# Degree sums in one block, the first mix finished slice by slice, and the last W_V product behind it

## The chip, the cores and the metric

The kernel runs on the 8 cores of one Trainium2 chip. The metric is the device time of one execution in microseconds, taken at the slowest core. Each core computes 8 of the 64 slices of x; the similarity graph, which needs all of x, is computed by every core for itself, and no data passes between the cores.

## What is computed

```python
# layer 1: x is (64, 128, 512); xn = transpose(x, (2, 0, 1))
x_norm = xn / max(norm(xn, axis=-1), 1e-12)
mean_sim = einsum('nbl,mbl->nm', x_norm, x_norm) / B        # 512 x 512
A = mean_sim where column is in the row's top 153 (self excluded), else 0
deg = A.sum(axis=0)
dinv = where(deg > 0, rsqrt(deg), 0)
An = dinv[:, None] * A * dinv[None, :]
out = einsum('sd,sbl->dbl', An, xn @ weight) + bias
x = layernorm(x + transpose(out, (1, 2, 0)))
# layer 2, per slice: causal kernels from W_lang and W_grav, values from W_V and W_O
K = w_l * K_l + (1 - w_l) * K_g                             # 128 x 128 per slice
x = layernorm(x + (K @ (x @ W_V.T)) @ W_O.T)
```

## The kernel before

The 8 slices of a core are two groups of four. The program is written out by hand for each engine, and what stands in an engine's list runs in that order; semaphores tie the engines. There is no scheduler.

**Similarity** (until about 130 us on core 5). All of x streams through, and TensorE sums 512 x 512 similarities in banks 4 to 7.

**Graph and weights** (`graph_and_weights`). VectorE finds the 153 largest entries of each row: it counts against thresholds, takes what lies above (`take_above`), then two rounds of MAX and MATCH_REPLACE (`next_eights`, `take_eight`), with `past` (L873) saying which of the eights are wanted. `keep_taken` writes the four 128-row tiles of the graph into `w_rows` and counts `graph_ready`. Meanwhile TensorE works through `PRODUCTS` (L85): the products of W_lang (`ml`) and W_grav (`mg`) with themselves, the product of W_V and W_O (`vo`, four tiles, "W_V product 0 to 3" in what follows), x times the adjacency weight for the first four slices (`xw`) and for the second four (`next`). A product goes to one of banks 4 to 7; ScalarE copies it out (`read_product`, L718), GpSimd splits it into a high and a low float32r half (L785, L788) and counts `product_split`.

`degrees(k)` (L599) multiplies graph tile k by a column of ones: four products into the four columns of bank 0. `DEGREES_AFTER` (L91) puts block k behind `next` k. VectorE forms 1/deg from the sums (L943 to L948), ScalarE takes the root (L754) and scales the graph by it into high halves (L757, `graph_hi`), VectorE makes the low halves (L953, `graph_lo`). `GRAPH_BEFORE` says ahead of which product ScalarE does this.

The **first mix** (L647) multiplies the four `xw` slices by the graph, one bank a slice (0 to 3). For each of four graph tiles t there are 8 products with the high half (L652, L653) and 4 with the low half (L661). Ahead of the last four, ones times `diag` (L658) spreads dinv over all partitions; ScalarE copies it into `column` (L761). The semaphore `mixed` counts finished slices.

**Layers** (`layers`). VectorE multiplies each finished slice by `column` (`scale_mix`, L1418), adds bias and x (L1428), takes statistics (L1444, L1447); ScalarE takes the deviation (L1246), VectorE its inverse (`inverse`, L1454, L1456), ScalarE writes the normalised slice (L1259). TensorE's list `TENSOR_ORDER` goes on with the second mix's slices 0 and 1, the transposes of the normalised slices 0 and 1 (`h_t`, L1138), mix slice 2, transposes 2 and 3, mix slice 3, then the products of ml with the slices (`t_l`). Second mix slice n uses bank 4 + n; VectorE (`ht_low`, L1462) must have split all four transposed slices before `t_l` starts.

## Time and profile before

| | us |
|---|---|
| median of 3 runs | 284.29 (284.19 to 284.3) |
| the profiled execution | 283.84 |
| its span on the slowest core (core 5) | 282.0 |
| spans of all cores | 281.0 to 282.0 |
| TensorE matmul busy, core 5 | 269.2 |
| VectorE busy | 223.7 |
| ScalarE busy | 155.1 |
| GpSimd busy | 52.7 |

The span runs from the first to the last instruction of a core; the execution's own time has 1.84 us around it. In the names of the rows, PE is TensorE, PEld its weight load, DVE VectorE, ACT ScalarE, POOL GpSimd. A float32 product appears as two passes, so "x8" is four products of that type; a float32r product is one. Matmuls are pipelined: the distance between two starts is what one costs, and its shown duration is longer.

### The profile page before, as it was taken

The page shows a single profiled execution, that of the slowest core. Times are in us where ns is not written, and L with a number is a line of the kernel's source. Part 1 is how long each engine was busy: PE and PEld are TensorE (multiplying, and loading weights), DVE is VectorE, ACT ScalarE, POOL GpSimd, SP SyncE. Part 2 cuts the span into 40 slices and gives each one's busy share as a digit, 9 for nine tenths or more (in the row PEclk, how much of TensorE's full clock was granted, in tenths as well). Part 3 has the DMA queues.
Part 4 walks back from the last instruction along what each step waited for, and adds up shares of the span by engine and source line. Part 5 has one row for each costly group of instructions (what it writes and reads, how often), then busy time and mean ns, then how long its engine had stood idle before and what let it go on. Part 6 is the DMA issues. An engine that isn't in the chain of part 4 may idle for free.

```text
span 282.0 us, 4153 instructions; the slowest of 8 cores (281.0 to 282.0 us)
## 1 busy us (share of the span) xinstructions
PE 269.2 (95%) x1534; PEld 227.1 (81%) x1534; DVE 223.7 (79%) x401; ACT 155.1 (55%) x265; POOL 52.7 (19%) x72
## 2 busy tenths in 40 slices
PE   8999989999999999999999999978999999999991
PEld 4777778889889889888888998757888987987860
DVE  0799999999999997996999833186977274697984
ACT  3675965914443822697992563025456233737864
POOL 4000000000000000004986955500000110221310
PEclk9999999999999999999999999997999999999998
DMA  6999980434599100004100000032000000000033
GB/s 178 318 326 318 316 322 13 163 137 156 186 334 315 65 0 0 0 2 101 51 2 1 3 0 0 2 82 68 0 0 2 0 0 2 1 1 0 29 122 149
DMA packets 7318, 26.56 MB, mean 94 GB/s; under 512 B 1024, under 2 KB 1152, under 8 KB 6144
## 3 DMA queue, kind: packets, MB, share of 16 engines
q1 hardware_dynamic: 7296, 26.28, 28.7%
q8 instruction: 12, 0.20, 0.3%
q14 instruction: 10, 0.08, 0.1%
HBM read 24.18 MB, written 2.10 MB: 93 GB/s over the span
## 4 chain that ended last, share of the span: by engine, by line
PE 78%; DVE 13%; ACT 4%; issue 3%; ACTq 0%; DVEq 0%
PE bank L444 19%; PE bank L451 10%; PE bank L1119 8%; PE bank L1120 8%; PE bank L1121 8%; PE bank L630 4%; PE bank L427 3%; PE bank L625 3%; DVE xn L377 3%; DVE sq L286 2%; PE bank L448 2%; PE bank L478 2%; DVE stats L1444 2%; PE bank L435 1%; ACT signs L706 1%
## 5 line engine op out<-in xcount | busy, mean ns | idle before, releaser
L444 PE MATMUL bank<-xn_lo,xn_hi 128*128 128x512 f32 x256 | 94.9, 401 | 1.0 <-DVE xn_lo L383 0.9
L451 PE MATMUL bank<-xn_hi 128*128 128x256 f32 x256 | 71.8, 281 | 0.0
L444 PEld LDWEIGHTS bank<-xn_lo,xn_hi 128*128 128x128 f32 x256 | 48.2, 188 | 9.4 <-DVE xn_lo L383 1.5
L451 PEld LDWEIGHTS bank<-xn_hi 128*128 128x128 f32 x256 | 48.2, 188 | 2.7
L324 ACT ACTIVATE xn_hi<-xn 128x1024 fp32r<-128x1024 f32 (+1 forms) x33 | 33.5, 1030 | 26.0 <-DVE xn L377 25.6
L377 DVE TENSOR_TENSOR xn<-x_ring,bank 128x1024 f32<-128x1024 f32 (+1 forms) x33 | 38.6, 1185 | 2.9 <-PE bank L435 2.9
L383 DVE TENSOR_TENSOR xn_lo<-xn,xn_hi 128x1024 fp32r<-128x1024 f32 (+1 forms) x33 | 38.9, 1188 | 0.0
L309 ACT ACTIVATE sq<-x_ring 128x2048 f32<-128x2048 f32 (+2 forms) x18 | 30.5, 1716 | 2.4 <-DMA x_ring<-in_x 2.4
L286 DVE TENSOR_TENSOR sq<-sq 128x512 f32<-128x512 f32 (+2 forms) x25 | 31.5, 1263 | 0.0
L769 POOL TENSOR_TENSOR vo_low<-raw_v,v_high 128x512 fp32r<-128x512 f32 x4 | 5.1, 1275 | 126.1 <-ACT v_high L673 126.1
L732 ACT ACTIVATE full<-bank 128x512 f32<-128x512 f32 (+3 forms) x26 | 11.3, 458 | 14.5 <-PE bank L630 7.2
L448 PE MATMUL bank<-xn_hi 128*128 128x256 f32 x64 | 17.9, 280 | 0.0
L638 PE MATMUL bank<-four_parts 128*128 128x512 f32 (+3 forms) x96 | 16.2, 324 | 0.8 <-ACT full L732 0.8
L638 PEld LDWEIGHTS bank<-four_parts 128*128 128x128 f32 x96 | 14.2, 189 | 2.3 <-ACT full L732 1.5
L1469 DVE TENSOR_TENSOR t_lo<-bank,t_hi 128x512 fp32r<-128x512 f32 x16 | 10.7, 682 | 6.5 <-ACT t_hi L1270 6.5
L317 ACT ACTIVATE root<-bank 128x32 f32<-128x32 f32 (+3 forms) x12 | 2.3, 189 | 24.4 <-PE bank L427 24.3
L1270 ACT ACTIVATE t_hi<-bank 128x512 fp32r<-128x512 f32 x16 | 9.3, 593 | 10.2 <-PE bank L1121 10.1
L478 PE MATMUL bank<-idle_tile 128*128 128x512 bf16 x44 | 12.1, 417 | 1.3 <-DVE idle_tile L386 1.3
L1418 DVE TENSOR_TENSOR w_rows<-bank,column 128x512 f32<-128x512 f32 x8 | 5.2, 687 | 10.0 <-ACT column L761 10.0
L1246 ACT ACTIVATE sd<-moments,eps 128x1 f32<-128x1 f32 x16 | 4.7, 295 | 15.2 <-DVE moments L1447 15.0
L427 PEld LDWEIGHTS bank<-rows,sq 128*128 128x128 f32 x96 | 11.7, 191 | 1.4 <-DVE sq L286 1.0
L448 PEld LDWEIGHTS bank<-xn_hi 128*128 128x128 f32 x64 | 12.2, 191 | 0.0
(269 smaller groups left out, 594.1 us busy)
## 6 DMA issues: line engine op xcount, KB each, us to landing
x_ring<-in_x SPq DMA_DIRECT2D x6, 2048.0 KB, 12.6
x_ring<-in_x SPq DMA_DIRECT2D x3, 1024.0 KB, 11.7
x_sb<-in_x_own SPq DMA_DIRECT2D x8, 256.0 KB, 6.7
out<-raw_o SPq DMA_DIRECT2D x8, 256.0 KB, 2.1
raw_l<-in_L_gnn_W_lang SPq DMA_DIRECT2D x1, 1024.0 KB, 13.1
raw_g<-in_L_gnn_W_grav SPq DMA_DIRECT2D x1, 1024.0 KB, 15.7
raw_v<-in_L_gnn_W_V SPq DMA_DIRECT2D x1, 1024.0 KB, 15.3
raw_o<-in_L_gnn_W_O SPq DMA_DIRECT2D x1, 1024.0 KB, 18.8
```

The costliest lines, as they stand in the source:

```text
L286: engine.tensor_tensor(sq[:, k % 2, 0:half, :], sq[:, k % 2, 0:half, :], sq[:, k % 2, half:2 * half, :], ALU.add).then_inc(done, 1)
L309: nc.scalar.activation(sq[:, k % 2, first:last, :], x_ring[:, ring_rows(FIRST_ROW[k] + first, last - first), :], ACT.Square).then_inc(squa ...
L324: nc.scalar.activation(xn_hi[:, slots(u), :], xn[:, slots(u), :], ACT.Copy).then_inc(hi_ready, 1)
L377: nc.vector.tensor_tensor(xn[:, slots(u), :], x_ring[:, ring_rows(FIRST_SLICE[u], UNITS[u]), :], norm_bank(k)[:, None, :].to_broadcast([P, ...
L383: nc.vector.tensor_tensor(xn_lo[:, slots(u), :], xn[:, slots(u), :], xn_hi[:, slots(u), :].bitcast(F32), ALU.subtract).then_inc(lo_ready, 1)
L444: nc.tensor.matmul(banks[t][:], left, xn_lo[:, s, :], start=start, stop=stop and t > 0, skip_group_check=True)
L448: nc.tensor.matmul(banks[0][:, a * P:(b + 1) * P], left, xn_hi[:, s, a * P:(b + 1) * P], start=False, stop=stop, skip_group_check=True)
L451: return nc.tensor.matmul(hh(banks, t).rearrange("p (m n) -> p m n", n=P), left, blocks[:, a:b + 1:b - a, :], start=start and t in (0, 2), ...
L638: last = nc.tensor.matmul(target, parts[a][:, k, tile_cols(t)], parts[b][:, k, 0:width(kind, t)], start=(k == 0 and n_pass == 0), stop=(k ...
L1119: nc.tensor.matmul(out_ap, lh, rh, start=first, stop=False)
L1120: nc.tensor.matmul(out_ap, lh, rl, start=False, stop=False)
L1121: return nc.tensor.matmul(out_ap, ll, rh, start=False, stop=last)
```

## The change

1. A degree product multiplies by 64 columns of ones and writes 64 equal columns; VectorE reads every 64th. Block 0 stays behind `next` 0, blocks 1 to 3 all follow `next` 1.
2. ScalarE scales the graph ahead of reading `next` 2.
3. The mix's first three tiles are as before. Ahead of the fourth comes the dinv product, then the fourth tile slice by slice, three products a slice, each counting `mixed`. W_V product 3 comes behind the mix. The second mix's slice 2, which uses the same bank 6, waits until product 3 is split.
4. ScalarE copies `column` ahead of reading product 3.
5. VectorE computes `past` behind the first round's four MAX, and does `scale_mix` of each slice right ahead of that slice's residual.

```diff
--- before.py
+++ after.py
@@ -86,9 +86,11 @@
             + [("xw", b) for b in range(GROUP)] + [("vo", 2)] + [("next", b) for b in range(GROUP)] + [("vo", 3)])
 FULL_SLOTS = 4
 HIGHS_FIRST = 6
+SAME = 64
 
 HIGH_ON_POOL = ("ml", "vo", "xw")
-DEGREES_AFTER, GRAPH_BEFORE = tuple(("next", b) for b in range(GROUP)), ("vo", 3)
+DEGREES_AFTER = {("next", 0): (0,), ("next", 1): (1, 2, 3)}
+GRAPH_BEFORE, AFTER_MIX = ("next", 2), ("vo", 3)
 READ_BEFORE_COUNT = ((0,), (1,), (2,))
 
 
@@ -539,6 +541,8 @@
         w_parts = weight_parts(four_parts)
         scal = c["scal"]
         degree_bank = banks[0]
+
+        degree_sums = degree_bank[:, 0:NT * SAME:SAME]
         ident4 = c["ident"][:, None, :].to_broadcast([P, NT, P])
 
         turned, sim_ready = sem("turned"), sem("sim_ready")
@@ -600,12 +604,14 @@
 
                 pe.wait_ge(graph_ready, k + 1)
                 for t in range(NT):
-                    last = nc.tensor.matmul(degree_bank[:, t:t + 1], graph[:, k, tile_cols(t)], c["ones"][:, 0:1],
+                    last = nc.tensor.matmul(degree_bank[:, t * SAME:(t + 1) * SAME], graph[:, k, tile_cols(t)],
+                                            c["ones"][:, 0:SAME],
                                             start=(k == 0 and t == 0), stop=(k == NT - 1), skip_group_check=True)
                 if k == NT - 1:
                     last.then_inc(degrees_ready, 1)
 
-            for n, (kind, t) in enumerate(PRODUCTS):
+            def product(n):
+                kind, t = PRODUCTS[n]
                 bank = product_bank(n)
                 free_product_bank(pe, n)
                 if kind == "bad":
@@ -614,7 +620,7 @@
                         last = nc.tensor.matmul(bank[:, 0:1], c["ones"][:], bad_sum[:, i:i + 1], start=(i == 0),
                                                 stop=(i == 1))
                     last.then_inc(bad_summed, 1)
-                    continue
+                    return
                 if (kind, t) == ("next", 0):
                     pe.wait_ge(next_in, 16 * GROUP)
                 if kind == "xw":
@@ -641,27 +647,38 @@
                         if (n, k) == (0, 1):
                             turn()
                 last.then_inc(product_ready, 1)
-                if (kind, t) in DEGREES_AFTER:
-                    degrees(DEGREES_AFTER.index((kind, t)))
-
-            for t in range(NT):
+
+            for n, (kind, t) in enumerate(PRODUCTS):
+                if (kind, t) == AFTER_MIX:
+                    continue
+                product(n)
+                for k in DEGREES_AFTER.get((kind, t), ()):
+                    degrees(k)
+
+            def spread_dinv():
+                free_product_bank(pe, dinv_at)
+                pe.wait_ge(diag_ready, 1)
+                nc.tensor.matmul(dinv_bank[:], c["ones"][:], diag[:], start=True, stop=True).then_inc(dinv_spread, 1)
+
+            pe.wait_ge(product_split, products_until("xw", GROUP - 1))
+            for t in range(NT - 1):
                 pe.wait_ge(graph_hi_ready, t + 1)
-                if t == 0:
-                    pe.wait_ge(product_split, products_until("xw", GROUP - 1))
                 for b in range(GROUP):
                     nc.tensor.matmul(banks[b][:], xw_hi[:, b, t, :], graph_hi[:, t, :], start=(t == 0), stop=False)
                     nc.tensor.matmul(banks[b][:], xw_lo[:, b, t, :], graph_hi[:, t, :], start=False, stop=False)
                 pe.wait_ge(graph_split, t + 1)
-                if t == NT - 1:
-                    free_product_bank(pe, dinv_at)
-                    pe.wait_ge(diag_ready, 1)
-                    nc.tensor.matmul(dinv_bank[:], c["ones"][:], diag[:], start=True, stop=True
-                                     ).then_inc(dinv_spread, 1)
                 for b in range(GROUP):
-                    last = nc.tensor.matmul(banks[b][:], xw_hi[:, b, t, :], graph_lo[:, t, :], start=False,
-                                            stop=(t == NT - 1))
-                    if t == NT - 1:
-                        last.then_inc(shared["mixed"], 1)
+                    nc.tensor.matmul(banks[b][:], xw_hi[:, b, t, :], graph_lo[:, t, :], start=False, stop=False)
+
+            spread_dinv()
+            t = NT - 1
+            pe.wait_ge(graph_split, NT)
+            for b in range(GROUP):
+                nc.tensor.matmul(banks[b][:], xw_hi[:, b, t, :], graph_hi[:, t, :], start=False, stop=False)
+                nc.tensor.matmul(banks[b][:], xw_lo[:, b, t, :], graph_hi[:, t, :], start=False, stop=False)
+                nc.tensor.matmul(banks[b][:], xw_hi[:, b, t, :], graph_lo[:, t, :], start=False, stop=True
+                                 ).then_inc(shared["mixed"], 1)
+            product(PRODUCTS.index(AFTER_MIX))
 
         @block.scalar
         def _(act):
@@ -756,9 +773,10 @@
                     for k in range(NT):
                         nc.scalar.activation(graph_hi[:, k, :], graph[:, k, 0:N], ACT.Copy, scale=deg[:, 2, k:k + 1]
                                              ).then_inc(graph_hi_ready, 1)
+                if PRODUCTS[n] == AFTER_MIX:
+                    act.wait_ge(dinv_spread, 1)
+                    nc.scalar.activation(kept["column"][:], dinv_bank[:], ACT.Copy).then_inc(shared["column_ready"], 1)
                 read_product(n)
-            act.wait_ge(dinv_spread, 1)
-            nc.scalar.activation(kept["column"][:], dinv_bank[:], ACT.Copy).then_inc(shared["column_ready"], 1)
 
         @block.gpsimd
         def _(pool):
@@ -870,10 +888,6 @@
                     take_above(t - 1)
             dve.wait_ge(above_ready, NT)
 
-            nc.vector.scalar_tensor_tensor(out=past[:], in0=count[:, :, None].to_broadcast([P, NT, 8 * FAST_ROUNDS]),
-                                           scalar=-1.0, in1=c["rank"][:, None, :].to_broadcast([P, NT, 8 * FAST_ROUNDS]),
-                                           op0=ALU.mult, op1=ALU.is_le).then_inc(past_ready, 1)
-
             nc.vector.tensor_scalar(outside[:, 0, :], count[:], float(TOPK), None, ALU.is_gt, ALU.add,
                                     accum_out=bad_sum[:, 0:1]).then_inc(bad_ready, 1)
             nc.vector.tensor_scalar(outside[:, 1, :], count[:], float(TOPK - 8 * FAST_ROUNDS), None, ALU.is_lt, ALU.add,
@@ -903,6 +917,10 @@
                                                op0=ALU.is_equal, op1=ALU.mult).then_inc(graph_ready, 1)
 
             next_eights(0)
+
+            nc.vector.scalar_tensor_tensor(out=past[:], in0=count[:, :, None].to_broadcast([P, NT, 8 * FAST_ROUNDS]),
+                                           scalar=-1.0, in1=c["rank"][:, None, :].to_broadcast([P, NT, 8 * FAST_ROUNDS]),
+                                           op0=ALU.mult, op1=ALU.is_le).then_inc(past_ready, 1)
             drop_unwanted(0)
             dve.wait_ge(bad_summed, 1)
             nc.vector.tensor_copy(any_bad[:], bad_bank[:, 0:1]).then_inc(bad_known, 1)
@@ -940,12 +958,12 @@
 
 
             dve.wait_ge(degrees_ready, 1)
-            nc.vector.tensor_scalar(deg[:, 0, :], degree_bank[:, 0:NT], 1.2e-38, None, ALU.max
+            nc.vector.tensor_scalar(deg[:, 0, :], degree_sums, 1.2e-38, None, ALU.max
                                     ).then_inc(degree_step, 1)
             dve.wait_ge(degree_step, 1)
             nc.vector.reciprocal(deg[:, 1, :], deg[:, 0, :]).then_inc(degree_step, 1)
             dve.wait_ge(degree_step, 2)
-            nc.vector.scalar_tensor_tensor(out=deg[:, 1, :], in0=degree_bank[:, 0:NT], scalar=0.0, in1=deg[:, 1, :],
+            nc.vector.scalar_tensor_tensor(out=deg[:, 1, :], in0=degree_sums, scalar=0.0, in1=deg[:, 1, :],
                                            op0=ALU.is_gt, op1=ALU.mult).then_inc(degree_step, 1)
             dve.wait_ge(degree_root, 1)
             for k in range(NT):
@@ -1126,6 +1144,9 @@
                 if b == 0:
                     pe.wait_ge(shared["column_ready"], 1)
                 pe.wait_ge(shared["product_split"], products_until("next", b))
+                if b == 2:
+
+                    pe.wait_ge(shared["product_split"], products_until(*PRODUCTS[-1]))
                 for t in range(NT):
                     last = split_product(bank[:], (next_parts[0][:, b, t, :], next_parts[1][:, b, t, :]),
                                          (graph[0][:, t, :], graph[1][:, t, :]), t == 0, t == NT - 1)
@@ -1574,13 +1595,15 @@
                 nc.vector.tensor_tensor(flat(kt_lo), own_bank(g, 1)[:], f32(flat(kt_hi)), ALU.subtract
                                         ).then_inc(kt_split, 1)
 
-            for b in range(GROUP):
-                scale_mix(0, b)
+            scale_mix(0, 0)
             residual(0, 0, 0)
+            scale_mix(0, 1)
             residual(0, 0, 1)
             inverse(0, 0, 0)
+            scale_mix(0, 2)
             residual(0, 0, 2)
             inverse(0, 0, 1)
+            scale_mix(0, 3)
             residual(0, 0, 3)
             inverse(0, 0, 2)
             inverse(0, 0, 3)
```

How TensorE's list changes between W_V product 2 and the mix. Before (`x_next` times `adj_sb` is `next`, ones with `w_rows` is a degree block, `o_high,v_high` opens product 3):

```order
L625 MATMUL bank6<-adj_sb,x_next 128x128 x4
L603 MATMUL bank0<-ones,w_rows 128x1 x4
L625 MATMUL bank7<-adj_sb,x_next 128x128 x4
L603 MATMUL bank0<-ones,w_rows 128x1 x4
L625 MATMUL bank4<-adj_sb,x_next 128x128 x4
L603 MATMUL bank0<-ones,w_rows 128x1 x4
L625 MATMUL bank5<-adj_sb,x_next 128x128 x4
L603 MATMUL bank0<-ones,w_rows 128x1 x4
L630 MATMUL bank6<-o_high,v_high 128x512
```

and in the change:

```order
L631 MATMUL bank6<-adj_sb,x_next 128x128 x4
L607 MATMUL bank0<-ones,w_rows 128x64 x4
L631 MATMUL bank7<-adj_sb,x_next 128x128 x4
L607 MATMUL bank0<-ones,w_rows 128x64 x12
L631 MATMUL bank4<-adj_sb,x_next 128x128 x4
L631 MATMUL bank5<-adj_sb,x_next 128x128 x4
L667 MATMUL bank0<-four_parts 128x512
L668 MATMUL bank0<-four_parts 128x512
```

The three last degree blocks have moved ahead of `next` 2 and 3, and product 3 has gone from this place: the mix (`bank0<-four_parts`) follows at once. Its 12 rows now stand behind the last slice of the mix.

ScalarE's list around `column`, before (`deg` and the `four_parts` rows behind it scale the graph, the `full` row behind them reads product 3, `sd` is the first deviation):

```order
L732 ACTIVATE full<-bank 128x512 [waits product_split,product_ready]
L734 ACTIVATE t_hi<-bank 128x512
L754 ACTIVATE deg<-deg 128x4 [waits degree_step]
L757 ACTIVATE four_parts<-w_rows,deg 128x512 [waits degree_root]
L757 ACTIVATE four_parts<-w_rows,deg 128x512 x3
L732 ACTIVATE full<-bank 128x512 [waits product_split,product_ready]
L761 ACTIVATE column<-bank 128x512 [waits dinv_spread]
L1242 UNCONDITIONAL_BRANCH
L1246 ACTIVATE sd<-moments,eps 128x1 [waits moments_ready] x2
L1259 ACTIVATE raw_g<-w_rows,sd 128x512 [waits ln_ready]
```

and in the change:

```order
L771 ACTIVATE deg<-deg 128x4 [waits degree_step]
L774 ACTIVATE four_parts<-w_rows,deg 128x512 [waits degree_root]
L774 ACTIVATE four_parts<-w_rows,deg 128x512 x3
L749 ACTIVATE full<-bank 128x512 [waits product_split,product_ready]
L751 ACTIVATE t_hi<-bank 128x512
L749 ACTIVATE full<-bank 128x512 [waits product_split,product_ready]
L751 ACTIVATE t_hi<-bank 128x512
L778 ACTIVATE column<-bank 128x512 [waits dinv_spread]
L749 ACTIVATE full<-bank 128x512 [waits product_split,product_ready]
L1263 UNCONDITIONAL_BRANCH
L1267 ACTIVATE sd<-moments,eps 128x1 [waits moments_ready] x2
L1280 ACTIVATE raw_g<-w_rows,sd 128x512 [waits ln_ready]
```

The graph's scaling has moved ahead of the reads of `next` 2 and 3, and `column` ahead of the read of product 3; that read now stands directly before the first deviation.

VectorE's list at the start of the layers, before (`bank,column` is `scale_mix`):

```order
L1418 TENSOR_TENSOR w_rows<-bank,column 128x512 [waits mixed,column_ready]
L1418 TENSOR_TENSOR w_rows<-bank,column 128x512 [waits mixed] x3
L1428 SCALAR_TENSOR_TENSOR w_rows<-w_rows,bias_sb,x_sb 128x512 [waits xb_in0,read_mix]
L1444 BN_STATS stats<-w_rows 128x6 [waits x_added]
L1447 BN_AGGR moments<-stats 128x2 [waits stats_ready]
L1428 SCALAR_TENSOR_TENSOR w_rows<-w_rows,bias_sb,x_sb 128x512 [waits xb_in1,read_mix]
L1444 BN_STATS stats<-w_rows 128x6 [waits x_added]
L1447 BN_AGGR moments<-stats 128x2 [waits stats_ready]
```

and in the change:

```order
L1439 TENSOR_TENSOR w_rows<-bank,column 128x512 [waits mixed,column_ready]
L1449 SCALAR_TENSOR_TENSOR w_rows<-w_rows,bias_sb,x_sb 128x512 [waits xb_in0,read_mix]
L1465 BN_STATS stats<-w_rows 128x6 [waits x_added]
L1468 BN_AGGR moments<-stats 128x2 [waits stats_ready]
L1439 TENSOR_TENSOR w_rows<-bank,column 128x512 [waits mixed]
L1449 SCALAR_TENSOR_TENSOR w_rows<-w_rows,bias_sb,x_sb 128x512 [waits xb_in1,read_mix]
L1465 BN_STATS stats<-w_rows 128x6 [waits x_added]
L1468 BN_AGGR moments<-stats 128x2 [waits stats_ready]
L1475 RECIPROCAL sd<-sd 128x1 [waits sd_ready]
L1477 SCALAR_TENSOR_TENSOR sd<-moments,sd 128x1 [waits inverse_ready]
```

The scaling of slices 1, 2 and 3 has moved from ahead of the first residual to between the residuals; the first `inverse` now stands behind two scalings instead of four.

## Rows read from the trace of the kernel before

**Rows 1.** The page: its fourth part, the chain that ended last, by engine.
```profile
PE 78%; DVE 13%; ACT 4%; issue 3%; ACTq 0%; DVEq 0%
```

**Rows 2.** The cores: span and mean granted TensorE clock.
```profile
core 1: 281.9 us, clock 0.997
...
core 5: 282.0 us, clock 0.991
```

**Rows 3.** Windows of core 5: us, busy time by engine, then PEclk, DMA share, GB/s.
```profile
160.00:170.00 10.00, 10.00 (x78) 9.48 (x77) 5.22 (x13) 6.64 (x13) 6.30 (x7) 1.00 0.01 2
...
192.00:196.00 4.00, 4.00 (x12) 3.16 (x12) 3.15 (x9) 2.72 (x5) 0.00 (x0) 0.59 0.23 66
```

**Rows 4.** Waits of PE, core 5, 150 to 282 us: total, times, longest.
```profile
PE bank L1138 <- ACT raw_g L1259: 3.0, 2, 1.7
```

**Rows 5.** Timeline of PE, core 5, 160 to 171 us: start, duration, then the instructions.
```profile
162.13 1.14 PE L625 MATMUL bank<-adj_sb,x_next 128*128 128x128 f32 x8
...
163.10 0.95 PE L603 MATMUL bank<-ones,w_rows 128*128 128x1 f32 x8
...
163.91 1.14 PE L625 MATMUL bank<-adj_sb,x_next 128*128 128x128 f32 x8
...
167.49 0.47 PE L630 MATMUL bank<-o_high,v_high 128*128 128x512 f32 x1
...
170.35 0.40 PE L652 MATMUL bank<-four_parts 128*128 128x512 f32 x1
```

**Rows 6.** The same, core 5, 180 to 200 us.
```profile
180.37 1.02 PE L658 MATMUL bank<-diag,ones 128*128 128x512 f32 x2
...
187.45 0.39 PE L1121 MATMUL bank<-four_parts,t_hi 128*128 128x512 f32 x1
...
196.24 1.04 PE L1138 MATMUL bank<-ident,raw_g 128*128 128x128 f32 x8
...
199.86 0.39 PE L1119 MATMUL bank<-ht_hi,ml_hi 128*128 128x512 f32 x1
```

**Rows 7.** The same, core 1.
```profile
188.91 0.39 PE L1121 MATMUL bank<-four_parts,t_hi 128*128 128x512 f32 x1
...
199.75 0.39 PE L1119 MATMUL bank<-ht_hi,ml_hi 128*128 128x512 f32 x1
```

**Rows 8.** Timeline of ACT, core 5.
```profile
168.51 2.57 ACT L757 ACTIVATE four_parts<-w_rows,deg 128x512 fp32r<-128x512 f32 x4
...
181.43 0.60 ACT L761 ACTIVATE column<-bank 128x512 f32<-128x512 f32 x1 [6.26 <-PE bank L658]
...
187.94 0.29 ACT L1246 ACTIVATE sd<-moments,eps 128x1 f32<-128x1 f32 x1 [1.39 <-DVE moments L1447]
...
188.18 0.81 ACT L1259 ACTIVATE raw_g<-w_rows,sd 128x512 f32<-128x512 f32 x1
```

**Rows 9.** Timeline of DVE, core 5.
```profile
182.06 2.49 DVE L1418 TENSOR_TENSOR w_rows<-bank,column 128x512 f32<-128x512 f32 x4 [9.96 <-ACT column L761]
...
184.46 0.74 DVE L1428 SCALAR_TENSOR_TENSOR w_rows<-w_rows,bias_sb,x_sb 128x512 f32<-128x512 f32 x1
...
186.13 0.75 DVE L1428 SCALAR_TENSOR_TENSOR w_rows<-w_rows,bias_sb,x_sb 128x512 f32<-128x512 f32 x1
...
198.71 0.74 DVE L1428 SCALAR_TENSOR_TENSOR w_rows<-w_rows,bias_sb,x_sb 128x512 f32<-128x512 f32 x1
```

**Rows 10.** Timeline of POOL, core 5: both halves of the last W_V product's split.
```profile
178.21 0.61 POOL L785 CAST vo_hi<-full 128x512 fp32r<-128x512 f32 x1
...
178.91 1.31 POOL L788 TENSOR_TENSOR vo_lo<-full,vo_hi 128x512 fp32r<-128x512 f32 x1
```

**Rows 11.** Timeline of POOL, then of DVE, core 5, 269 to 271 us.
```profile
269.80 1.30 POOL L1390 TENSOR_TENSOR ml_lo<-w_rows,ml_hi 128x512 fp32r<-128x512 f32 x1 [2.78 <-ACT ml_hi L1286]
...
269.46 0.16 DVE L1456 SCALAR_TENSOR_TENSOR sd<-moments,sd 128x1 f32<-128x1 f32 x1
...
270.14 0.98 DVE L1456 SCALAR_TENSOR_TENSOR sd<-moments,sd 128x1 f32<-128x1 f32 x1
```

## Prediction

> **What bounds the kernel now.** I read the page's chain first. TensorE holds 78% of it [rows 1], so a microsecond off TensorE's own waits is a microsecond off the run, and one off another engine counts only where TensorE waits for it. The waits of TensorE come second: from 150 us to the end almost all of its idle time is one item, the transposes of the normalised slices (L1138), which waited twice, 3.0 us in all, for ScalarE's normalisation [rows 4]. The timeline around it comes third. On core 5 the last matmul of the second mix's second slice starts at 187.45, and t_l, the next long run, starts at 199.86 [rows 6]: 12.41 us. What lies between, packed, is 7.47: the pair of transposed slices from 196.24 with the mix of one slice behind it takes 199.86 - 196.24 = 3.62 [rows 6], there are two such groups, and 0.23 goes for the matmul itself. So 4.94 us are lost there on core 5.
>
> **The cores differ, and the slowest counts.** Core 1 has 199.75 - 188.91 = 10.84 for the same work [rows 7], a loss of 3.37. The 1.57 between the cores is clock: core 5's window from 192 to 196 shows a granted clock of 0.59, which mixes 1.2 with 2.4 GHz, after the engine stood idle [rows 3]. Core 1 ends 0.1 us ahead of core 5 [rows 2] because it came to this place later. Only core 5 has this stretch; the other seven cores lose what core 1 loses.
>
> **Why TensorE waits.** After the first mix everything goes through VectorE. It starts at 182.06, when ScalarE's `column` (181.43) is there [rows 8, 9], scales four slices in a row, and only then makes the first residual (184.46). The change starts that chain earlier and gives TensorE other work in the meantime.
>
> **Degree sums.** All times from here on are core 5's. A `next` product and a degree block together take 163.91 - 162.13 = 1.78 us, 16 passes at 0.111, and the two blocks start 0.97 and 0.81 apart [rows 5]. A pass that moves 128 columns and one that moves a single column so cost the same within 0.02, since each loads a 128 x 128 float32 weight. I price the 64 columns at nothing; the bounds are 0, and 4 x (0.97 - 0.81) = 0.64 us if 64 columns cost the whole difference. The columns are hidden by the weight load; were that cover gone, the upper bound is the price. The three last blocks come before `next` 2 and 3 instead of between them, so the sums are ready 1.7 us earlier: 48 passes of the 64 (16 x 0.111 = 1.78 less). VectorE's three small steps and ScalarE's scaling of the graph (168.51, four tiles in 2.57 [rows 8]) move with them: the first high tile is ready at about 168.51 - 1.7 + 0.65 + 0.14 = 167.6. TensorE has its `next` products behind it at 167.49, where W_V product 3 now starts [rows 5]. **Cost: 0.1 us**, between 0 and 0.4; every later tile takes TensorE 2.7 us and ScalarE 0.65.
>
> **VectorE's `past`** moves behind the four MAX operations. Its reader waits for both anyway, and the sum of them is unchanged: 0, between -0.1 and +0.1. The matmul that reads the count of bad rows isn't kept waiting by it now.
>
> **Product 3 behind the mix.** It took 170.35 - 167.49 = 2.86 [rows 5] and takes the same behind it: the sum on TensorE is unchanged. The mix starts 2.75 earlier. Three tiles are 36 matmuls; 44 took 180.37 - 170.35 = 10.02 [rows 5, 6], so 8.20 for 36, and the dinv product starts at 167.6 + 8.2 = 175.8. `column` follows 1.06 later (180.37 to 181.43) and VectorE another 0.63: **177.5 instead of 182.06**. The first slice of the mix is complete at about the same time, being only three matmuls behind dinv. GpSimd's `diag` comes 1.9 us earlier as well and is ready some 4 us ahead of need. The four splits of `next` follow it in its queue, and they end at about 176.
>
> **VectorE slice by slice.** One scaling alone takes 2.49 - 3 x 0.60 = 0.69 (four end in 2.49, the next operation starts 2.40 on), one residual with its statistics 186.13 - 184.46 = 1.67 [rows 9]: 2.36 a slice. Two slices are done at 182.2. Here the change adds a wait. ScalarE reads product 3 before it takes the first deviation, and that product ends at 182.5: TensorE's sum is the same, so the second slice of the second mix still has its last matmul at 187.55, and 24 matmuls of 0.228 lie before its end. ScalarE is through by 183.0, the deviation takes 0.29 [rows 8], and slice 0 is normalised (0.81 [rows 8]) at 184.7, long before TensorE wants it at 187.8. Behind it on VectorE stand slices 2 and 3.
>
> **GpSimd beside VectorE.** GpSimd splits product 3 now from 183.1 to 183.8 and on to 185.1 (0.70 and 1.31 [rows 10]), while VectorE is in its slices; before, VectorE was idle then. What can happen stands near the end of the trace: the same small VectorE operation on two SBUF inputs takes 0.16 at 269.46, and 0.98 from 270.14, ending at 271.1 with GpSimd's 1.30 us operation [rows 11]. So I let the small one of slice 0 be held to 183.75 and the add of slice 2 to 185.15, 0.9 us together. Slice 1's factors then come at 186.8 + 0.3, its normalisation ends at 187.97, and with 0.14 of signalling TensorE may transpose it at 188.1. It wants it at 187.55 + 0.23 + 0.44 = 188.2. **Slack 0.1 us.** Slices 2 and 3 are ready at about 190.6 and 191.3, wanted at 191.4 and 191.8. VectorE splits the last transposed slice some 0.7 us before t_l wants it, and starts its next residual 1 us ahead of t_l, as it does now (198.71 against 199.86 [rows 6, 9]), so nothing behind t_l comes under new pressure. The second mix's third slice must now wait for product 3's split: ready at 185.1, wanted at 188.7.
> The Trainium skill, "SBUF — State Buffer", section "Who interferes with whom", says that a VectorE instruction with two SBUF inputs and a GpSimd instruction that reads SBUF exclude each other for their whole length. The trace agrees, with the 0.98 against 0.16 us above. Without this hold the slack at slice 1 would be 1.0 us and the time of the forecast the same; the rule speaks against the place where the change puts product 3.
>
> **The sum.** Gain on core 1: 3.37 - 0.1 = 3.27, so 281.9 becomes 278.6. On core 5: 4.94 - 0.1 = 4.84, so 277.2. The slowest core falls from 282.0 to 278.6. The profiled execution took 283.84, 1.84 more than its span, so 280.5 on its terms; the median of the runs is 284.29, 0.45 above it, and I forecast **280.9 us**.
>
> **The rivals.**
> 1. *As summed* (0.62). 280.5 to 281.3 with the bounds of the small terms.
> 2. *A piece of the gap stays* (0.25). Slice 1 or slice 3 is late because ScalarE's first deviation sits behind product 3 and GpSimd holds VectorE. For it: 0.1 us of slack and four terms that could each be off by as much. Against it: with slice 1 held twice it still arrives. Each 0.1 us late is 0.1 us lost; twice the hold (0.9 more) gives 281.8.
> 3. *More than summed* (0.06). In the timed runs the slowest core is one with a 1.2 GHz stretch, as core 5 is here. Its gain is 4.84: 279.5.
> 4. *The clock falls in the degree block* (0.03). TensorE gets 24 narrow passes in a row. Against it: from 160 to 170 half of its passes moved one column and the granted clock was 1.00 [rows 3]. One such stretch costs 1.57, which gives 282.5.
> 5. *Slower than before* (0.02). The same fall, but the clock stays at 1.2 GHz into the mix. In core 5's slow window 12 matmuls stand in 4 us in which 17 start at 0.228 each, and over a stretch wholly at 1.2 GHz half of the time is lost. From 6.8 us of such a stretch on (3.4 / 0.5) the gain is gone; 9 us give 285.4. No such stretch is in the profile after the start.
> 6. *The change does nothing* (0.02). That is so if `column` kept its time. Then VectorE's chain starts at 182 as now and the time is 284.2. Against it: dinv waits only for the graph's split, which is done by 170.
>
> **The numbers.** 280.9 is the likeliest case. The range 279.8 to 282.0 takes in case 1, nearly all of case 2 and the nearer part of case 3. About 0.2% (0.57 us) is what a measurement of this kernel can tell from no change. Faster by more than that are cases 1 to 4, together 0.96, less 0.01 for the end of case 2: 0.95. Within it: 0.03. Slower: 0.02.
>
> **What would show it.** Right: ScalarE's `column` near 176.9 and VectorE's first scaling near 177.5 on core 5's terms; TensorE's waits for ScalarE's normalisation gone or under 0.3 us; from the second slice's last matmul to t_l 7.5 us on every core, with a granted clock of 1.00. Wrong: a wait of over 0.5 us at L1138's successor; a window of 160 to 180 with a clock under 1.00; degree blocks further apart than 0.85 us; t_l early and TensorE's end not earlier by the same amount, which would mean that a later stage took the gain.

## The result, and the profile after

The changed kernel takes 280.21 us (280.09 to 280.39, six runs), the kernel before beside it 284.29 (283.81 to 284.86, six runs). The ratio is 0.9857 [0.9844, 0.987]: 4.1 us or 1.4% faster. 280.9 was forecast, with a range of 279.8 to 282.0. In the experiments further down, most executions have cores whose granted clock is near 0.89 from beginning to end, whatever the kernel; only the other cores (clock over 0.98), called undisturbed, are compared.

The profiled execution took 279.73, 1.73 more than its span. The page's span line, its fourth part (the chain by engine) and the cores with their granted clock:

```profile
span 278.0 us, 4154 instructions; the slowest of 8 cores (277.1 to 278.0 us)
```
```profile
PE 81%; DVE 11%; ACT 4%; issue 3%; ACTq 0%; DVEq 0%
```
```profile
core 1: 277.6 us, clock 0.995
...
core 3: 278.0 us, clock 0.996
...
core 5: 277.1 us, clock 0.994
```

Against [rows 1] the chain has moved from VectorE to TensorE. Against [rows 2] core 1 has gained 4.3 us of span and core 5 4.9, and core 5's clock is no longer below the others'. Of core 1's 4.3 us, 1.0 is not the change's: it reaches the first `next` product at 160.88, and in the first profile at 161.89. The cores of one execution come to this place up to 1.6 us apart, so the experiments below measure from it.

TensorE's timeline on core 3, the slowest, from the first `next` product to t_l (start, duration, instructions, idle time before; [rows 5 and 6] show the same places before):

```profile
161.25 1.05 PE L631 MATMUL bank<-adj_sb,x_next 128*128 128x128 f32 x8
...
163.92 2.79 PE L607 MATMUL bank<-ones,w_rows 128*128 128x64 f32 x24
166.55 2.00 PE L631 MATMUL bank<-adj_sb,x_next 128*128 128x128 f32 x16
168.46 0.47 PE L667 MATMUL bank<-four_parts 128*128 128x512 f32 x1
...
176.73 1.02 PE L661 MATMUL bank<-diag,ones 128*128 128x512 f32 x2
...
180.32 0.39 PE L636 MATMUL bank<-o_high,v_high 128*128 128x512 f32 x1
...
188.34 0.39 PE L1139 MATMUL bank<-four_parts,t_hi 128*128 128x512 f32 x1
188.57 1.04 PE L1159 MATMUL bank<-ident,raw_g 128*128 128x128 f32 x8
...
192.18 1.03 PE L1159 MATMUL bank<-ident,raw_g 128*128 128x128 f32 x8
...
195.81 0.39 PE L1137 MATMUL bank<-ht_hi,ml_hi 128*128 128x512 f32 x1
```

No row shows an idle time. From the second slice's last matmul to t_l there are 195.81 - 188.34 = 7.47 us, the packed value of the forecast to the hundredth. The 24 degree passes take 166.55 - 163.92 = 2.63, 0.110 each. Core 3's windows (columns as in [rows 3]) show TensorE full and at 2.4 GHz throughout; from 160 to 200 the granted clock is 1.00 on all eight cores:

```profile
160.00:170.00 10.00, 10.00 (x78) 9.41 (x77) 6.95 (x17) 5.38 (x10) 7.05 (x8) 1.00 0.01 2
170.00:200.00 30.00, 30.00 (x140) 24.59 (x139) 20.30 (x43) 11.50 (x24) 7.98 (x7) 1.00 0.14 36
```

The other engines on core 3, which is 0.97 later than core 5 at this point; ScalarE first, then VectorE, then GpSimd:

```profile
177.79 0.60 ACT L778 ACTIVATE column<-bank 128x512 f32<-128x512 f32 x1 [5.69 <-PE bank L661]
183.29 0.60 ACT L749 ACTIVATE full<-bank 128x512 f32<-128x512 f32 x1 [4.90 <-PE bank L636]
183.78 0.47 ACT L1267 ACTIVATE sd<-moments,eps 128x1 f32<-128x1 f32 x2
184.61 0.82 ACT L1280 ACTIVATE raw_g<-w_rows,sd 128x512 f32<-128x512 f32 x1 [0.36 <-DVE sd L1477]
...
187.79 0.82 ACT L1280 ACTIVATE raw_g<-w_rows,sd 128x512 f32<-128x512 f32 x1
```
```profile
178.56 0.69 DVE L1439 TENSOR_TENSOR w_rows<-bank,column 128x512 f32<-128x512 f32 x1 [7.39 <-PE bank L679]
179.28 0.75 DVE L1449 SCALAR_TENSOR_TENSOR w_rows<-w_rows,bias_sb,x_sb 128x512 f32<-128x512 f32 x1
...
184.10 0.16 DVE L1475 RECIPROCAL sd<-sd 128x1 f32<-128x1 f32 x1 [0.67 <-ACT sd L1267]
184.30 0.28 DVE L1477 SCALAR_TENSOR_TENSOR sd<-moments,sd 128x1 f32<-128x1 f32 x1
184.50 0.68 DVE L1439 TENSOR_TENSOR w_rows<-bank,column 128x512 f32<-128x512 f32 x1
185.21 1.28 DVE L1449 SCALAR_TENSOR_TENSOR w_rows<-w_rows,bias_sb,x_sb 128x512 f32<-128x512 f32 x1
```
```profile
183.95 0.61 POOL L803 CAST vo_hi<-full 128x512 fp32r<-128x512 f32 x1 [6.63 <-ACT full L749]
184.64 1.30 POOL L806 TENSOR_TENSOR vo_lo<-full,vo_hi 128x512 fp32r<-128x512 f32 x1
```

`column` at 177.79 and the first scaling at 178.56 are 176.82 and 177.59 on core 5, which comes 0.15 us earlier to the first `next` product than it did in the first profile. On the terms of the forecast they are 176.97 and 177.74; 176.86 and 177.5 were forecast. The row of the first scaling names the end of the mix's slice 0 (L679) as what released it, and not `column`: both have to be early. VectorE then waits 0.67 us for the deviation, because ScalarE reads product 3 first. Its add of slice 2 takes 1.28 instead of 0.75 while GpSimd's 1.30 us operation runs. Slice 1 is normalised at 187.79 + 0.82 = 188.61, and TensorE wants it at 188.57 + 0.44 = 189.01. With 0.14 of signalling (where TensorE does wait, it starts 0.14 behind the end of ScalarE's operation) the slack is 0.26 us, where 0.1 was forecast.

### The profile page after: what moved, and what is told of

It reads as the page before. It is cut to its first block, busy times and chain, and to the rows that moved or that the text cites. A ratio compares the mean times of both kernels' runs of the same rounds, so it can differ in the third digit from the quotient of the medians.

```text
span 278.0 us, 4154 instructions; the slowest of 8 cores (277.1 to 278.0 us)
## 1 busy us (share of the span) xinstructions
PE 268.1 (96%) x1534; PEld 226.2 (81%) x1534; DVE 224.3 (81%) x401; ACT 154.6 (56%) x265; POOL 52.7 (19%) x72
## 4 chain that ended last, share of the span: by engine, by line
PE 81%; DVE 11%; ACT 4%; issue 3%; ACTq 0%; DVEq 0%
PE bank L446 19%; PE bank L453 10%; PE bank L1139 9%; PE bank L1137 9%; PE bank L1138 9%; PE bank L636 4%; PE bank L429 3%; PE bank L631 3%; DVE sq L288 2%; DVE xn L379 2%; PE bank L450 2%; PE bank L480 2%; PE bank L437 2%; ACT signs L723 1%; PE bank L1159 1%
## 5 line engine op out<-in xcount | busy, mean ns | idle before, releaser
L480 PE MATMUL bank<-idle_tile 128*128 128x512 bf16 x44 | 12.9, 440 | 1.3 <-DVE idle_tile L388 1.3
L429 PE MATMUL bank<-rows,sq 128*128 128x8 f32 (+3 forms) x96 | 11.7, 247 | 0.1
```

The costliest lines, as they stand in the source:

```text
L429: last = nc.tensor.matmul(norm_bank(k)[:, t * rows:(t + 1) * rows], ss(k)[:, tile_cols(t)], c["rows"][rows][:], start=True, stop=True)
```

## The experiments

"Gap" is the time from the first `next` product to t_l on the undisturbed cores of the profiled execution, which doesn't depend on how late a core arrives; "span" is the median over all undisturbed cores of all executions (their number); the last column has the executions in which all eight were undisturbed.

| kernel | gap | span | executions |
|---|---|---|---|
| before | 37.84 to 37.86; core 2 38.20; core 5 39.43 | 281.8 (146) | 283.97, 284.2 |
| the change | 34.56 to 34.59 | 278.0 (92) | 279.73 (profiled), 280.09 to 280.39 |
| four scalings first | 34.55 to 34.58 | 277.9 (38) | |
| product 3 ahead | 35.54 to 35.56 | 279.1 (50) | 280.96, 281.16 |
| degree blocks spread | 36.33 to 36.35; 37.90 to 37.96 | 279.8 (34) | 283.78, 283.93 |
| dinv inside | 35.18 to 35.22 | 278.4 (20) | |
| dinv inside, scalings first | 35.24 to 35.27 | 278.5 (28) | |
| one column | 36.06; 37.69 | 280.2 (24) | |
| read after | 34.56 to 34.59 | 278.1 (26) | 280.37 |
| before, waits filled | 37.77 to 37.79; one core 38.12 | 281.0 (36) | 283.58 |
| `past` early | 34.56 to 34.60; one core 34.93 | 277.7 (24) | |
| early reads | 34.56 to 34.59 | 277.3 (38) | 279.66 |
| early reads, one block | 34.61 to 34.65 | 277.4 (34) | 279.78, 279.95 |

My theory: TensorE's list decides, the degree blocks in one place, dinv's early place and product 3 as filler close the gap, and everything else lies beside it. The rival: VectorE's slices, ScalarE's read or GpSimd's hold carry part of the gain or cost part of it. The change itself ran again as the base.

> The change itself once more, beside the three kernels that undo one part of it, and with the spans of each core of the timed runs of the kernel before. Theory (the gain at the slowest core is 3.3 us, and more where a core of the kernel before has the stretch at 1.2 GHz): the slowest span of a run is 278.0 to 278.6 here, and in the runs of the kernel before 282.0 to 282.9, above 282.0 where the slowest core has a mean clock under that of the others. Rival (the extra 0.7 us of the gain is between chips or launches): before and after differ by 3.4 us here.

Its cores had 277.1 to 278.8 and the gap of the change's first profile. The slowest undisturbed core of an execution (where there were at least four) had 278.6 to 278.8, up to 0.2 over what was expected. In the ten such executions of the kernel before that ran beside it the slowest had 282.1 to 282.7, always with a mean clock of 0.992 or less, as expected.

**Four scalings first.** VectorE's order of before, all else as in the change:

```diff
-            scale_mix(0, 0)
+            for b in range(GROUP):
+                scale_mix(0, b)
             residual(0, 0, 0)
-            scale_mix(0, 1)
             residual(0, 0, 1)
```

> The change with VectorE's four scalings in a row ahead of the first residual again. Theory (TensorE wants normalised slice 1 at a fixed time, and what sets slice 1 is ScalarE's read of W_V product 3 and GpSimd's split of it): VectorE is held behind that anyway, the two scalings that now come early fill the wait, and the time is that of the change within 0.2 us. Rival (VectorE's chain from its first scaling sets it): slice 1 comes 1.3 us later, 1.0 of it beyond the slack, and the time is 1.0 us above the change.

The gap is the same. With `column` this early the interleaving is worth nothing. VectorE's small operation was held for 1.29 us (core 1), and slice 1 still came in time:

```profile
184.44 1.29 DVE L1477 SCALAR_TENSOR_TENSOR sd<-moments,sd 128x1 f32<-128x1 f32 x1
```

**Product 3 ahead of the mix**, and ScalarE's read with it:

```diff
-                if (kind, t) == AFTER_MIX:
-                    continue
                 product(n)
...
-            product(PRODUCTS.index(AFTER_MIX))
```

> The change with W_V product 3 ahead of the mix again, on TensorE and in ScalarE's reads; all else stays. Theory: the mix and dinv come 2.8 us later, VectorE starts at about 180.3 on core 5's terms, slice 1 is late by 0.5 to 0.9 us for TensorE, and the time is 0.5 to 0.9 above the change. Rival (moving product 3 is the whole gain, the rest only goes with it): the time is near that of the kernel before, 3 us or more above the change.

The gap is 0.98 longer, just over the expected. On core 1, TensorE's timeline where the wait has come back:

```profile
189.85 0.63 PE L1155 MATMUL bank<-ident,raw_g 128*128 128x128 f32 x4 [0.94 <-ACT raw_g L1276]
```

So undoing the filler alone costs 1.0 of the 3.3 us. It is the wait as it would stand without it, not the 2.86 us of the product.

**Degree blocks spread**, one behind each `next`, with ScalarE's scaling where the change has it:

```diff
-DEGREES_AFTER = {("next", 0): (0,), ("next", 1): (1, 2, 3)}
+DEGREES_AFTER = {("next", b): (b,) for b in range(GROUP)}
```

> The change with one degree block behind each next product again (64 columns each). Theory: the sums are ready 1.7 us later, TensorE stands before the first product of the mix for 1.7 to 1.8 us, nothing gives it back, and the time is 1.7 to 1.8 above the change. Rival (the idle time is given back, since everything behind it has slack): less than 0.8 above the change.

Five cores lose 1.77, as expected. The other three lose 3.35, and the executions 3.6. TensorE waits the same 1.7 us on all, but on cores 0, 3 and 4 the clock falls behind it. The waits of TensorE and the window of core 0:

```profile
PE bank L667 <- ACT four_parts L774: 1.7, 1, 1.7
```
```profile
170.00:175.00 5.00, 4.12 (x11) 3.28 (x12) 2.74 (x4) 4.49 (x8) 1.33 (x2) 0.66 0.00 0
```

My expectation for the whole execution was missed. I had priced the wait and not what a wait can do to the clock, and a metric taken at the slowest core picks up the cores on which it happens.

**Dinv inside**: the last tile in the order of before (eight high products, dinv, four low), first with the scalings interleaved, then with four scalings first.

```diff
-            spread_dinv()
             t = NT - 1
-            pe.wait_ge(graph_split, NT)
+            pe.wait_ge(graph_hi_ready, NT)
             for b in range(GROUP):
                 nc.tensor.matmul(banks[b][:], xw_hi[:, b, t, :], graph_hi[:, t, :], start=False, stop=False)
                 nc.tensor.matmul(banks[b][:], xw_lo[:, b, t, :], graph_hi[:, t, :], start=False, stop=False)
+            spread_dinv()
+            pe.wait_ge(graph_split, NT)
+            for b in range(GROUP):
```

> The change with the first mix's last tile as it was: eight high products, dinv, four low products. VectorE's scalings stay between the residuals. Theory (the slack at slice 1 is set by ScalarE's read of product 3 and GpSimd's hold on VectorE, not by when the chain starts): column and the first scaling come 1.8 us later, normalised slice 1 no later than in the change within 0.3 us, the stretch from the first next product to t_l stays 34.6 us on undisturbed cores (35.0 at most). Rival (the chain's start sets slice 1): 1.8 us less the slack of 0.3, so 36.1 us and a time 1.5 above the change.

> Both undone: the last tile as it was and the four scalings first. Theory: the first residual starts at about 181.8 on core 5's terms, VectorE's chain is now itself behind GpSimd's hold, slice 1 is 0.2 to 0.6 us late for TensorE and the stretch from the first next product to t_l is 34.8 to 35.2 us. So these two parts together are worth 0.2 to 0.6 us, each alone nothing. Rival (they add up): 1.5 to 3 us.

The gap is 0.65 and 0.70 longer. Both are over what I had expected, the first by 0.2 (35.0 at most), the second by less than 0.1 (35.2 at most). ScalarE, VectorE and TensorE of the first, core 1, whose first `next` product starts at 160.26:

```profile
178.63 0.60 ACT L780 ACTIVATE column<-bank 128x512 f32<-128x512 f32 x1 [7.52 <-PE bank L661]
```
```profile
179.27 0.69 DVE L1441 TENSOR_TENSOR w_rows<-bank,column 128x512 f32<-128x512 f32 x1 [9.08 <-ACT column L780]
...
184.22 0.78 DVE L1479 SCALAR_TENSOR_TENSOR sd<-moments,sd 128x1 f32<-128x1 f32 x1
```
```profile
188.63 0.63 PE L1161 MATMUL bank<-ident,raw_g 128*128 128x128 f32 x4 [0.43 <-ACT raw_g L1282]
```

`column` comes 1.8 us later than in the change, counted from the first `next` product, and VectorE's first scaling 1.7. The 0.67 us for which VectorE waited for the deviation absorb part of this. It then meets GpSimd's split with another operation: the one that makes slice 0's factors, of one column, takes 0.78 instead of 0.16, and the add of slice 2 is back at 0.75. Of the 1.7 us TensorE feels 0.65. VectorE's interleaving isn't worth more than 0.1 here either. These kernels undo two things at once, dinv's place and the tile's order slice by slice; since the first scaling needs both, I did not separate them.

Undone one at a time with the rest in place, product 3 costs 0.98, the degree blocks 1.77 and the last tile 0.65. That is 3.40, near the 3.29 that closed, but these are not shares of the gain: the 1.7 us wait of the spread degree blocks is one that the kernel before did not have, because product 3 stood there.

**One column**, in the order of the change:

```diff
-SAME = 64
+SAME = 1
```

> The change with one column of ones in place of 64 (each degree sum one column, as before). Theory (a pass costs its weight load, 0.11 us): the 24 passes in a row still take 2.63 to 2.66 us start to start, the time is that of the change within 0.1 us, and the granted clock stays 1.00 from 160 to 180. Rival 1 (64 columns cost something): the 24 passes take up to 0.3 us less. Rival 2 (one-column passes in a row let the clock fall): a window under 1.00 behind them and the time 1.6 us above the change.

This is the rival's result. Windows of TensorE on core 1, then on core 6:

```profile
165.00:168.00 3.00, 3.00 (x26) 3.00 (x26) 0.89 (x4) 0.91 (x3) 2.76 (x3) 0.90 0.00 0
168.00:172.00 4.00, 4.00 (x19) 3.69 (x19) 2.74 (x4) 3.97 (x9) 0.29 (x1) 0.65 0.00 0
172.00:176.00 4.00, 4.00 (x19) 3.29 (x18) 0.00 (x0) 0.55 (x2) 4.00 (x4) 1.00 0.00 0
```
```profile
165.00:168.00 3.00, 3.00 (x15) 3.00 (x16) 0.50 (x3) 0.52 (x2) 1.35 (x2) 0.50 0.00 0
168.00:172.00 4.00, 4.00 (x18) 3.68 (x17) 2.74 (x4) 4.00 (x8) 0.66 (x1) 0.60 0.00 0
172.00:176.00 4.00, 4.00 (x19) 3.28 (x19) 0.00 (x0) 0.18 (x1) 4.00 (x4) 1.00 0.00 0
```

TensorE is never idle, and on cores 1 and 7 the 24 passes take 2.59 us, where 64 columns take 2.63. Yet the granted clock falls, on core 6 to 0.50 (1.2 GHz) for three whole microseconds. Three cores lose 1.49, core 6 3.12. It is no accident of one execution: all 24 undisturbed cores of its five executions show a mean clock of 0.982 to 0.988 and 279.4 to 280.9 us, and the 92 of the change 0.993 or more and at most 278.8. The 64 equal columns save nothing by themselves; what they do is keep the clock at 2.4 GHz while the degree blocks stand in a row. Between `next` products single columns did no harm [rows 3].

**Read after.** ScalarE reads product 3 behind the first normalisation instead of ahead of the first deviation:

```diff
                 if PRODUCTS[n] == AFTER_MIX:
...
+                    kept["read_last"] = lambda: read_product(len(PRODUCTS) - 1)
+                    continue
...
             normalise(0, 0, 0)
+            kept["read_last"]()
```

> The change with ScalarE's read of W_V product 3 behind its first normalisation instead of ahead of the first deviation; GpSimd's split moves with it. Theory: slice 0 is normalised 1 us earlier, GpSimd's split (then about 184 to 186) holds VectorE at slice 2 or 3, slice 1 is ready 0.3 to 1.0 us earlier, and the time stays that of the change within 0.1 us, since TensorE has no wait left there. Rival (a wait of TensorE is hidden in what the profile shows as busy): the time falls by more than 0.2 us.

The same time. VectorE loses its 0.67 us wait, and the hold moves to a later operation (0.92 to 0.93 us). No wait of TensorE was hidden there.

**Before, with its waits filled.** The kernel before, with products that nothing reads in the two waits of [rows 4]:

```diff
+                if g == 0 and b < 2:
+                    for _ in range((5, 6)[b]):
+                        nc.tensor.matmul(banks[7][:], ml[0][:, 3, 0:P], ml[0][:, 3, :], start=True, stop=True)
                 pe.wait_ge(h_ready, rows(g, b))
```

> The kernel before with idle products put into TensorE's two waits: 5 ahead of the first transposed slice, 6 ahead of the second; their results are used by nothing. Theory (the 0.7 us that the change gained beyond the 3.3 of its waits are stretches at 1.2 GHz in the kernel before, which some core gets after the waits): on every undisturbed core the granted clock is 1.00 from 186 to 200 and the first next product to t_l takes 37.8 to 37.9 us, where core 5 of the profile before took 39.4; the time falls by 0.3 to 0.9 against the kernel before. Rival (the clock has no part in the median): the time is that of the kernel before within 0.2 us. Rival 2 (the fill is in the way): over 38.2 us on the cores.

```profile
191.92 0.66 PE L1141 MATMUL bank<-ident,raw_g 128*128 128x128 f32 x4 [0.24 <-ACT raw_g L1262]
```

The row is core 0's, at the transposes of slice 1: TensorE still waits 0.24 us there, so the fill is not in its way. The gap stays, so the waits are VectorE's doing and not TensorE's. But the stretch at a lower clock is gone: all 36 cores show 0.994 or more, none over 282.0 us, the median 0.8 lower than before, the one undisturbed execution 0.4 to 0.6 lower. That is one execution, so the size for the metric is only roughly settled.

**`past` early**: VectorE's `past` back in its old place.

> The change with VectorE's past ahead of the MAX operations again. Theory (GpSimd's splits of the W_grav products hold past, an operation with two SBUF inputs, for about 1 us there, but VectorE has that slack before TensorE's first degree block): past takes about 1.3 us instead of 0.26, the graph's first tile is up to 0.5 us later, the first next product to t_l takes 34.6 to 34.7 us and the time is that of the change within 0.2. Rival (VectorE's selection sets the degree blocks): 0.4 to 0.6 us above the change.

Five of the six undisturbed cores have the gap of the change, and 277.7 against 278.0 in the spans is less than one core differs from another. On core 4 the gap is 34.93:

```profile
160.35 1.05 PE L631 MATMUL bank<-adj_sb,x_next 128*128 128x128 f32 x8
161.47 1.10 PE L607 MATMUL bank<-ones,w_rows 128*128 128x64 f32 x8
```

Its first degree block starts 1.12 us behind the `next` product instead of 0.88, because VectorE finished the graph's first tile only at 161.42. On this core VectorE's selection does set the degree blocks, as the rival has it. The same delay is on core 2 of the kernel before (1.13) and on one core of that kernel with its waits filled (1.11): 3 of the 20 profiled cores with `past` early, and none of the 56 with `past` late and a degree block in this place. The new place of `past` seems to take away a loss of 0.35 us that some cores had; these counts suggest it, and are too few to show it.

In the change, where it stands behind the MAX operations, `past` takes 0.26 us (core 3) instead of 1.29, since GpSimd's splits no longer hold it; the next small operation is held instead (0.92 against 0.26).

**Early reads.** TensorE's last waits ahead of the gap were for ScalarE's reads of W_lang products. ScalarE reads them ahead of its gains; then also all four degree blocks behind `next` 1, with 128 columns:

```diff
-READ_BEFORE_COUNT = ((0,), (1,), (2,))
+READ_BEFORE_COUNT = ((0,), (1, 2), (3,))
...
+                for product in READ_BEFORE_COUNT[n]:
+                    read_product(product)
                 if n == 0:
                     later_gains()
                 if n < len(DAMPED) - 1:
                     own_gain(n + 1)
-                for product in READ_BEFORE_COUNT[n]:
-                    read_product(product)
```

> The change with ScalarE reading W_lang products 0 and 2 earlier (product 0 ahead of the later gains, product 2 ahead of the third count), which takes away most of TensorE's 0.7 us of waits for ScalarE at 139 to 146. Theory: TensorE comes to the first next product 0.5 to 0.65 us earlier, VectorE's selection no earlier, so the first degree block waits up to 0.4 us, and the time is 0.2 to 0.4 under the change. Rival (ScalarE's later thresholds delay the graph by as much as TensorE gains): same time, or up to 0.3 above.

> The same with all four degree blocks behind next 1, and 128 equal columns for each sum instead of 64. Theory: the wait of the first block goes, the blocks cost the same as with 64 columns since each pass costs its weight load (0.11 us), the clock stays at 1.00, and the time is 0.4 to 0.65 under the change: 279.6 to 279.8 on an undisturbed chip. Rival (128 columns cost more than the weight load): the 32 passes take over 3.7 us. Rival 2 (32 narrow passes in a row let the clock fall as one-column passes do): a window under 1.00 between 160 and 172 and 1.5 us above the change.

TensorE's waits for those reads fall from 0.7 to 0.2 us, cores arrive at 160.0 to 161.1 instead of 160.3 to 161.9, and the slowest undisturbed core of an execution has 277.6 to 278.0 instead of 278.0 to 278.8. The spans say that the reads give 0.5 to 0.7 us, more than the 0.2 to 0.4 expected. The single block gives nothing more (0.05 longer in the gap) but shows the price of a pass once again, TensorE of core 0:

```profile
162.88 3.74 PE L607 MATMUL bank<-ones,w_rows 128*128 128x128 f32 x32
166.46 1.95 PE L631 MATMUL bank<-adj_sb,x_next 128*128 128x128 f32 x16
```

3.58 us for 32 passes of 128 columns are 0.112 each, against 0.110 with 64. The median spans, 277.3 and 277.4, do not tell the two kernels apart; both lie under the change's 278.0. One whole undisturbed execution at 279.66 and two at 279.78 and 279.95 are too few for an interval.

## Why the prediction came out

- **The gap closed.** Expected 3.37 on the ordinary core, less 0.1; measured 37.85 - 34.56 = 3.29. Expected 4.84 on core 5; measured 39.43 - 34.56 = 4.87. From t_l to the end both kernels take about 82.2, so no later stage took anything back.
- **The cost of the columns**: 0, as priced. The reason given, the weight load, covers the duration and misses what the columns are for. Rival 4 (the clock falls in the degree block) was set aside with the row of single columns between `next` products; with single columns in a row that argument fails, as the one-column kernel shows. With 64 it did not fall.
- **A sign that was badly set**: "degree blocks further apart than 0.85 us" was to show the prediction wrong. The three blocks are 2.63 / 3 = 0.88 apart, but eight passes at the forecast's own 0.111 are 0.89 already, so this sign says nothing.
- **The graph's high half**: priced 0.1. The mix starts 168.46 - 166.55 = 1.91 behind 16 passes worth 1.77, so 0.14 at most.
- **Product 3**: its sum on TensorE unchanged, yes. ScalarE and GpSimd came with it where expected; the hold cost VectorE 0.53 on the add and 0.12 on the small operation, where 0.9 together was allowed. With the slack 0.26 instead of 0.1, rival 2 (a piece of the gap stays) did not come. It was close, and that the small operation escaped the hold is partly luck of timing: with four scalings first it was held for 1.29, and with dinv inside, `column` 1.8 us later, a piece of 0.65 does stay.
- **The step that was mis-sized is the last**: 0.45 for the median over the profiled execution. The working took the slowest core from 282.0 to 278.6, and in the timed runs it is 278.4 to 278.6, with 1.75 around it 280.2. The forecast was 0.69 too high: 0.45 is this term, 0.15 the core and 0.09 the time around the span. The change's own profiled execution also lies 0.48 under its median, but for another reason: its latest core arrived at 161.25. The 278.6 was worked out from core 1 of the first profile, which arrived at 161.89, about as late as any core seen, so it already stood for a timed run, and the 0.45 came on top of it.
- **What the timed runs of the kernel before have** that its profiled execution had not is a late core with the low clock. Of its 146 undisturbed cores here 51 had a clock of 0.992 or less and spans of 281.8 to 282.7 (median 282.2), the other 95 a median of 281.5 and seldom over 282.0. In 24 of its executions with at least four undisturbed cores the slowest of them had a median of 282.3, and in 22 it was one with the low clock. The profiled execution had one such core, the earliest of all, and so it ended hardly later than core 1 (282.0 against 281.9). That a low mean clock stands for this stretch is inferred; of the kernel before, only core 5's windows show it.
- **The gain at the slowest core.** The change takes the stretch away with the waits, and the slowest core goes from 282.3 to 278.5: 3.8 and not 3.4. The other 0.3 of the 4.1 us stay open, as the runs of the kernel before beside the change have no spans on record. The measured 280.21 lies under the bounds of case 1 (280.5 to 281.3). Rival 3 (more than summed), at 0.06, named this mechanism and overpriced it at 4.84. That is the gain of one core, but after the change another core is the slowest, the one that arrives latest. The kernel before with its waits filled shows that the stretch hangs on the waits; how much of the median it makes is not settled by its one execution.

## What to carry to other kernels

Where TensorE waits on a long chain through other engines, move the smallest thing that starts the chain ahead (here the product that spreads dinv, and the mix's first slice with it), and put an independent product where the chain runs; its worth is the wait that is left without it, not its own length. When the metric is the slowest core, look at a wait's clock on every core: a wait can cost once for itself and once more for a stretch at a lower clock behind it, on cores that one profile may not show. Passes whose duration is set by the weight load can carry more columns for nothing, and in a long row of them that can decide the clock.

## What the runs showed of the hardware

- The granted clock can fall while TensorE is busy without a gap: behind a row of one-column float32 passes it was 0.50 over three microseconds on one core and 0.65 to 0.90 in windows of three and four on the others; with 64 and with 128 columns it stayed at 1.00.
- The same 1.7 us wait of TensorE brought a stretch with a granted clock of 0.66 on some cores (0 and 3) and none on another (core 5: 1.00) in the same execution.
- A float32 pass over a 128 x 128 weight cost 0.108 us with one column, 0.110 with 64 and 0.112 with 128.
- A small VectorE operation on SBUF, 0.16 us by itself, took 0.78 and 1.29 while GpSimd's 1.30 us split ran; a 0.75 us add took 1.28. Which operation is hit changes when the chain starts 1.7 us later, so the price has to be worked out for each place.
